# Top-56 sort on VectorE: one semaphore wait and one increment per graph, in place of one per four graphs behind a small memset

**Profiler page.** One profiled execution on the slowest core, in us unless ns is written; L12 is line 12 of the kernel. 1 busy time (PEld: TensorE's weight loads), 2 busy tenths in 40 slices (PEclk: granted clock), 3 DMA queues, 4 the chain that ended last, 5 costly groups with the idle time before them and its releaser, 6 DMA issues.

```text
span 1342.0 us, 33796 instructions
## 1 busy us (share of the span) xinstructions
PE 1244.3 (93%) x10255; PEld 662.6 (49%) x10255; DVE 1231.9 (92%) x4996; ACT 1266.0 (94%) x1927; POOL 783.2 (58%) x1173
## 2 busy tenths in 40 slices
PE   3899999999999999999999999999999999999985
PEld 2545455455545445545445554545554554554532
DVE  6799999999999999999999999999999999999764
ACT  1599999999999999999999999999999999999994
POOL 1156656666666656666566665666666655666664
PEclk9999999999999999999999999999999999999997
DMA  2000111110011110001111001111001111000000
GB/s 68 21 18 16 29 33 33 33 33 4 28 32 32 32 32 12 24 28 32 32 32 29 7 28 32 32 32 32 4 28 32 32 32 32 14 22 28 20 13 16
DMA packets 78683, 35.57 MB, mean 27 GB/s; under 512 B 37392, under 2 KB 78352, under 8 KB 78608
## 3 DMA queue, kind: packets, MB, share of 16 engines
q1 hardware_dynamic: 78608, 34.78, 9.2%
HBM read 22.19 MB, written 12.58 MB: 26 GB/s over the span
## 4 chain that ended last, share of the span: by engine, by line
PE 49%; ACT 27%; issue 12%; DVE 11%; POOL 1%; ACTq 0%; POOLq 0%; DVEq 0%
PE ps_v L898 12%; PE ps_v L909 9%; ACT hbuf L658 7%; ACT wbuf L663 6%; PE ps_a L935 5%; ACT sbuf L653 5%; PE ps_a L945 4%; PE ps_arg L888 4%; DVE srt_w L1207 3%; PE ps_b L1040 3%; PE ps_b L1059 2%; DVE srt L1200 2%; ACT sq L675 2%; ACT pexp L741 2%; ACT ranked L712 2%
## 5 line engine op out<-in xcount | busy, mean ns | idle before, releaser
L653 ACT ACTIVATE sbuf<-ps_v,b1c 128x1024 f32<-128x1024 f32 x288 | 338.0, 1174 | 17.8 <-PE ps_v L898 17.8
L898 PE MATMUL ps_v<-ebuf,w1z 64*128 64x512 f32 x1152 | 331.5, 643 | 0.0
L658 ACT ACTIVATE hbuf<-sbuf 128x1024 f32<-128x1024 f32 x288 | 323.0, 1122 | 0.0
L909 PE MATMUL ps_v<-hbuf,w2bd 64*64 64x512 f32 x2304 | 315.5, 618 | 3.4 <-ACT wbuf L663 3.3
L663 ACT ACTIVATE wbuf<-ps_v 128x1024 f32<-128x1024 f32 x288 | 309.2, 1074 | 2.2 <-PE ps_v L909 2.2
L1374 DVE SCALAR_TENSOR_TENSOR t<-wbuf,einv,t 128x512 f32<-128x512 f32 x288 | 217.1, 754 | 1.4
L522 POOL TENSOR_TENSOR var<-var,eps 128x4 f32<-128x4 f32 x128 | 36.9, 289 | 297.0 <-DVE var L1280 297.0
L649 ACT ACTIVATE ebuf<-ps_arg 128x512 f32<-128x512 f32 x288 | 190.9, 663 | 2.7 <-PE ps_arg L888 2.7
L888 PEld LDWEIGHTS ps_arg<-ranked,c16s 128*128 128x128 f16 x1792 | 82.8, 98 | 218.5 <-issue 216.1
L565 POOL TENSOR_TENSOR prod<-t 128x256 f32<-128x256 f32 x160 | 129.4, 809 | 89.3 <-DVE t L1374 89.3
L1207 DVE MATCH_REPLACE8 srt_w<-srt,srt_w 128x128 f32<-128x128 f32 x640 | 169.5, 279 | 0.0
(11 more groups left out here) (200 smaller groups left out, 2465.0 us busy)
## 6 DMA issues: line engine op xcount, KB each, us to landing
adj_t<-in_adj SPq DMA_DIRECT2D x32, 256.0 KB, 2.9
adj_c<-in_adj SPq DMA_DIRECT2D x32, 256.0 KB, 3.4
x_t<-in_x SPq DMA_DIRECT2D x32, 128.0 KB, 2.9
x_h<-x SPq DMA_DIRECT2D x32, 128.0 KB, 1.7
x_h<-h SPq DMA_DIRECT2D x32, 128.0 KB, 1.7
out<-ofin SPq DMA_DIRECT2D x32, 128.0 KB, 2.0
c16s<-in_table SPq DMA_DIRECT2D x1, 576.0 KB, 4.8
c32s<-in_table SPq DMA_DIRECT2D x1, 387.0 KB, 5.4
```

The costliest lines, as they stand in the source:

```text
L653: act.activation(sbuf1[q][:, :], ps_v1[:, :], ACT.Exp, bias=b1c[:, 0:1]).then_inc(s1_done, 1)
L658: act.activation(hbuf[q][:, :], sbuf1[q][:, :], ACT.Ln, bias=1.0).then_inc(h_done, 1)
L898: m = pe.matmul(ps_v1[:, 512 * i:512 * i + 512], w1z[k, i, :], e_of(u)[k, :], start=True, stop=True)
L909: m = pe.matmul(ps_v2[o, 512 * e:512 * e + 512], w2bd[k, k], hbuf[q][k, 512 * i:512 * i + 512], start=True, stop=True)
```

**Starting point.**

- time, median of 3: 1343.13 us (1341.39 to 1343.7)
- time of the profiled execution: 1343.85 us
- span in the profile: 1342.0 us, 33796 instructions
- TensorE matmul busy: 1244.3 us, 93%
- VectorE busy: 1231.9 us, 92%, 4996 instructions
- ScalarE busy: 1266.0 us, 94%
- GpSimd busy: 783.2 us, 58%
- sort, VectorE: `match_replace` of `srt_w` / of `adj_t`: 169.5 us (640 at 279 ns) / 34.0 us (128 at 281 ns)
- sort, VectorE: value load ahead of it: 54.6 us (640) and 11.1 us (128)
- sort, VectorE: `max` of `srt_w` / of `adj_t`: 167.1 us (768 in both, 282 ns, by the page) / of it 27.8 us of `adj_t` (128 at 281 ns)
- sort, VectorE: memset of `gate`: 13.2 us (224 at 59 ns) and 11.3 us (192 at 59 ns)
- chain that ended last: TensorE 49%, ScalarE 27%, issue 12%, VectorE 11%, GpSimd 1%

**Reference program.**

```python
def _L3_gnn_ref(x, distances, W1, b1, W2, b2):
    centers = 0.1 * jnp.arange(N_RBF, dtype=distances.dtype)        # N_RBF = 150
    e_k = jnp.exp(-GAMMA * (distances[..., None] - centers) ** 2)
    h = ssp(jnp.einsum('bijk,kf->bijf', e_k, W1) + b1)
    w_l = ssp(jnp.einsum('bijf,fg->bijg', h, W2) + b2)
    return jnp.sum(x[:, :, None, :] * w_l, axis=2)

h = jnp.maximum(_layernorm(x, axis=-1), 0.0)
x = x + _L0_gnn_ref(h, adj, L0_gnn_theta)      # Chebyshev, order 4
h = jnp.maximum(_layernorm(x, axis=-1), 0.0)
x = x + _L1_gnn_ref(h, adj, L1_gnn_kernel)     # normalised adjacency, relu
h = jnp.maximum(_layernorm(x, axis=-1), 0.0)
x = x + _L2_gnn_ref(h, adj, L2_gnn_beta)       # attention with adj in the logits
h = jnp.maximum(_layernorm(x, axis=-1), 0.0)
x = x + _L3_gnn_ref(h, adj, L3_gnn_W1, L3_gnn_b1, L3_gnn_W2, L3_gnn_b2)
```

**Modification.**

`sort_max` and `sort_remove` lose the memset of the one-column tile `gate` that carried the wait. Each `max` and each `match_replace` now waits itself for the instruction on the same graph before it, and each increments the semaphore, so a tile counts 52 steps in place of 13. No wait is left on the last graph of the group before. The first `max` group still waits for the input and for `parts_done`, once, ahead of its first instruction. The waits on the whole sort (in `load` and `counts`) go by SORT_STEPS and keep their meaning. No instruction changes its place in any engine's order.

```diff
         srt_w = sb("srt_w", [128, G, N])
-        gate = sb("gate", [128, 1])
...
-        SORT_STEPS = 2 * (TOP // 8) - 1
+        SORT_STEPS = G * (2 * (TOP // 8) - 1)
...
                 if r == 0:
                     dve.wait_ge(adj_in[p], 32 * (k + 1))
                     upto(dve, parts_done, T)
-                else:
-                    dve.wait_ge(sort_step, SORT_STEPS * T + 2 * r)
-                dve.memset(gate[:, :], 0.0)
                 for g in range(G):
-                    m = dve.max(srt[:, g, 8 * r:8 * r + 8], (srt_w if r else adj_t[p])[:, g, :])
-                m.then_inc(sort_step, 1)
+                    if r:
+                        dve.wait_ge(sort_step, SORT_STEPS * T + G * (2 * r - 1) + g + 1)
+                    dve.max(srt[:, g, 8 * r:8 * r + 8], (srt_w if r else adj_t[p])[:, g, :]).then_inc(sort_step, 1)
 
             def sort_remove(T, k, p, r):
-                dve.wait_ge(sort_step, SORT_STEPS * T + 2 * r + 1)
-                dve.memset(gate[:, :], 0.0)
                 for g in range(G):
-                    m = dve.match_replace(srt_w[:, g, :], srt[:, g, 8 * r:8 * r + 8], (srt_w if r else adj_t[p])[:, g, :], 0.0)
-                m.then_inc(sort_step, 1)
+                    dve.wait_ge(sort_step, SORT_STEPS * T + G * 2 * r + g + 1)
+                    dve.match_replace(srt_w[:, g, :], srt[:, g, 8 * r:8 * r + 8], (srt_w if r else adj_t[p])[:, g, :], 0.0)\
+                        .then_inc(sort_step, 1)
```

**Effect.** Run time stayed within half a per cent, down by 0.14%.

| | before | after |
|---|---|---|
| median of 19 runs each | 1343.54 us (1341.39 to 1344.79) | 1341.2 us (1339.9 to 1343.17) |
| ratio, 95% interval | | 0.9986 [0.998, 0.9992] |
| span in the profile | 1342.0 us | 1338.7 us |

The change takes 0.14%, about 1.9 us by the ratio and 2.3 us by the medians.

A forecast was written before the change was run, and what follows sets the result against it. TensorE, ScalarE and VectorE release each other in turn in the loop; tile 0's sort is the chain before it. 1.7 + 0.2 + 0.7 = 2.6 us, less 0.3, gives 1340.8 us; 8 in 10 between 1337.0 and 1347.0.

The forecast's parts named there:

- 1.9 us for the start: Ahead of the loop: 6 rounds x 0.28 = 1.7 us in tile 0's sort, 0.2 us for max4, remove4 of tile 1.
- 0.7 us for memsets in the loop: Sort groups on the loop's chain (remove5, max6): only the memsets go, 0.02 to 0.03 us per period, 0.7 us over 30.
- 0.3 us back as a reserve: Taken off the summed gain of 2.6 us, for start work that may bind instead.
- The drain between two sort groups costs 0.13 us: Between neighbouring sort groups: a drain costs about 0.13 us, a memset about 0.02 us; waits per graph remove both, 2.09 to 1.80 us.
- In the loop VectorE is freed of 0.4 us per tile that nobody uses: Three touching pairs per tile, some 0.4 us: two in slot 19 ahead of cosines, where VectorE waits anyway, one off the chain.
- The kernel would have ended slower: Waits and increments cost sort instructions their 0.08 us overlap: 0.6 us per period, some 20 us, so 1362 us; slower 0.22.

**Why the prediction was right, and which of its terms was not.**

A tile is four graphs, and each of the 32 tiles is sorted once; the first sort stands alone at the start of the kernel, the second ahead of the loop, and the others run inside a loop of one period per tile. The main cause: the change shortens the first sort, for which every later step waits, by 1.6 us (from its first max to the counts, the instructions that read its result, 13.48 us before, 11.87 us after), and this lead reaches the end. With the new waits in the first two sorts only, the kernel took 1341.04 us against 1343.29, ratio 0.9986 [0.9977, 0.9995], the same as the whole change (1341.2 against 1343.54 us, 0.9986 [0.998, 0.9992]). With the new waits in the loop only it took 1342.74 us, ratio 0.9998 [0.9989, 1.0007], 1.7 us more than with the new waits at the start only.

The time was forecast at 1340.8 us and measured at 1341.2. That they lie so close is in part luck. The forecast took off 1.9 us for the start and 0.7 us for memsets in the loop and gave 0.3 us back as a reserve, 2.3 us in all. The traces show 1.76 us at the start and nothing for the memsets; the measured gain is 1.9 us by the ratio. Point by point:

- **The drain between two sort groups costs 0.13 us, and a wait on an instruction four places back costs nothing: right.** A round of the first sort went from 2.09 to 1.81 us; 1.80 was worked out. It is the drain that goes: the time in which VectorE finishes the instruction before it and has not yet started the next. The two parts of the change, each done alone, say which one does it: without the memset but with a wait on the group's last graph a round took 2.08 us, with a wait per graph but with the memset 1.85 us. So it is whom the instruction waits for. With a wait for the instruction directly ahead, 0.91 us pass from the start of four max to the next instruction; with a wait for one four places back 0.78 us.
- **The first sort gives 1.7 us, and the one pair of touching groups in the second sort that was on the chain another 0.2: right within 0.15 us.** The first sort gave 1.61 us and the pair 0.15 us: from the first max to the counts of the second sort pass 51.04 us before and 49.28 us after, 1.76 us less. In the two other kernels that wait once per group in these two sorts it took 51.0 and 51.1 us, and in the three others that wait once per graph and have no memset there 49.3 us. At the first cosines, the product that VectorE forms once per period from a result of TensorE, the lead was 1.70 us, and it was never lost. The 0.3 us taken off for other work that might bind at the start was not needed.
- **In the loop VectorE is freed of 0.4 us per tile that nobody uses: right.** Its wait for TensorE ahead of those cosines rose from 31.9 to 44.5 us, 12.6 us for 32 tiles. Two max instructions (0.38 us) added per tile in front of the cosines left the time where it was, 1341.28 us, and the wait fell to 33.3 us.
- **In the loop the memsets in the last two groups of a sort, which stand on the path to TensorE's next work, give 0.7 us: not shown.** This is the term that missed. The two traces of before and after differ by 0.4 us over 30 periods (1193.83 and 1193.43 us), but the kernel with the new waits at the start only has a loop of 1193.09 us with every memset in place, so that difference can't be put down to the memsets. The rows of the last groups themselves show no such price: the stretch of the chain through both groups, up to the start of the counts' last instruction, takes 5.91 us before (609.20 to 615.11) and 5.90 us after (607.33 to 613.23). The forecast had read 0.02 us for a memset from an interval in which the first max also starts, and took it as saved wherever a memset stood; in front of a drain the two memsets of a round cost 0.006 us together (2.083 against 2.077 us).
- **The kernel would have ended slower if a wait and an increment cost each sort instruction its overlap with the next: they don't.** Four max with a wait and an increment each take 0.86 us in one record, 0.19 us apart, as three without them did before (0.66 us). The Trainium skill, page "VectorE: DVE Perf Modes", section "The DRAIN you can't avoid", says that a semaphore after every instruction adds nothing to a row of eight VectorE copies. The traces agree for a wait that is long fulfilled, with 0.19 us either way. For a wait on the instruction directly ahead they differ: it adds 0.13 us, and there the measurement decides.

Of the 3.3 us between the two traced executions 1.2 us lie behind the last sort. They are not the change's: between the last two cosines pass 38.92 us before and 37.70 us after, but also 37.70 us in the kernel with the new waits in the first two sorts only and in the one that lost its memsets and kept one wait per group. It is the trace of before that stands apart. The busy times in the tail (stretch in us; its length, busy us of TensorE, its weight loads, VectorE, ScalarE, GpSimd; granted clock of TensorE; DMA share; GB/s), first before, then after:

```profile
1300.00:1320.00 20.00, 16.84 (x104) 6.94 (x104) 10.48 (x16) 17.55 (x24) 10.73 (x15) 0.83 0.00 1
```

```profile
1300.00:1320.00 20.00, 15.83 (x108) 7.24 (x108) 10.37 (x21) 18.07 (x25) 10.56 (x15) 0.91 0.01 3
```

The granted clock of TensorE in these 20 us was 0.83 in the traced execution before and 0.91 after. That can be only part of it: with two max instructions added in mid-sort the clock was 0.83 there too, and 38.00 us passed. The rest is open.

What also stays open is whether the loop gains anything at all. A gain of up to about 0.02 us per period would not be seen above the 0.7 us by which the loop's length differs between the traces of two kernels whose loop is sorted alike, and the interval of the times with the new waits in the loop only would allow 1.5 us.

**What to carry to other kernels.**

Where VectorE works through independent items in turn, let each instruction wait for its own item's last step and not for the last item of the group before: with four items the drain that goes was 0.13 us each time two groups touch. Then count only the groups that touch on the path that sets the end; here that was one sort at the start, with 12 drains, and one pair of groups in the second sort, while 0.4 us per tile in the loop only lengthened the next wait. To learn what a stretch in a loop is worth, add a known piece of work to it and read both the time and the granted clock. And read nothing into a difference between two traces that is no larger than the one between two kernels with the same loop, here 0.7 us.

**What the runs showed of the hardware that was not expected.**

- More work on the stretch that TensorE waits for cost more than its length. With 0.38 us added per tile, in the last sort group, TensorE idled 1.20 in place of 0.82 us once per period of 40 us. In six of thirty periods of the traced execution (1364.5 us) its clock then stood at half, 1.2 GHz, for some 7 us, and each of these periods was 3.0 us longer; the median of four runs was 1369.09 us in place of 1341.2. The Trainium skill, page "TensorE: Matmul & The Clock Gate", section "HAM oscillation — how this bites in real kernels", describes how idle stretches inside a loop send the clock back to half again and again; the trace agrees in kind, with 0.50 granted at 660 to 664 us behind an idle stretch of 1.20 us. The other 24 periods had the same idle stretch and kept the full clock, so that it alone makes the clock fall is not shown. In no other traced execution here did the clock fall inside the loop.
- In that kernel only some 0.21 of the 0.38 us came through per period while the clock held. ScalarE, busy 198.1 of 200 us in the loop, may be nearly as close to setting the period as the stretch through VectorE is, but how the rest is absorbed was not tried.
- TensorE's clock also moves the start by some tenths of a microsecond. The eight matmuls of the second dense layer at about 55 us took 1.09, 1.21, 1.77, 1.97 or 1.99 us in different kernels, against 1.09 us in the loop at full clock and 1.98 us where 0.50 was granted. From the counts of the second sort to the first cosines passed 22.62 us with 1.09 us, 23.02 with 1.21, 23.06 with 1.77, 23.27 with 1.97 and 23.28 to 23.34 with 1.99. The clock column shows 1.00 at that time in all but one of the traces, so this is argued from the lengths of the matmuls.
- Two one-column memsets of 0.06 us each, one per sort group, cost a round 0.006 us together where the next instruction would have waited anyway (2.083 against 2.077 us), and 0.035 us where it would not (1.850 against 1.815 us).
